# Retention attention with a mixture of experts: whole groups in attention, work moved from VectorE to ScalarE

## The chip, the cores and the metric

One core of one Trainium2 chip. Times are microseconds (us) of device time. Five engines work beside each other, each in the order of its own instruction list, and meet only at semaphores: TensorE (PE; its weight loads are listed as PEld), VectorE (DVE), ScalarE (ACT), GpSimd (POOL) and SyncE (SP), which here only starts DMAs. TensorE writes its products to PSUM, which has 8 banks of 128 x 512 fp32.

## The reference, cut to what matters

x is 2 x 2048 tokens of 128 features; all is fp32. Everything starts from the layer norm of x. Two branches read it, and their results are added to x.

```python
xn = _layernorm(x, axis=-1)
x = x + _L0_attn_ref(xn, ...) + _L0_ffn_ref(xn, ...)
# _L0_attn_ref: 4 layers, 8 heads of 16
Q = _rotate((x @ Wq)...); K = _rotate((x @ Wk)...); V = x @ Wv
att = einsum('bnhd,bmhd->bhnm', Q, K) * Dm       # Dm: gamma_h ** (n - m) for n >= m
Y = einsum('bhnm,bmhd->bnhd', att, V)            # then normalised per head, * gn_s + gn_b
Yr = (swish(xln @ Wg) * Y) @ Wo + X              # xln = layer norm of X
X = gelu(_layer_norm(Yr) @ W1) @ W2 + Yr
# _L0_ffn_ref: 8 experts, each token goes to its best one (capacity 641), gelu MLP 128-512-128
```

## The kernel before

Decay makes attention recurrent: within a piece of 64 tokens (a half chunk) scores are computed as they are, and all that lies earlier enters through a 16 x 16 state per head. A group is 4 chunks of 128 tokens; there are 8 groups in each of 4 layers, so 32 pieces of work, which `run_steps` walks in steps t = -1 to 33. `stages(t)` says what a step does: projection of group t + 1 (s1), attention of t (s2), per-head norm of t - 1 (s3), output product, second layer norm and MLP of t - 2 (s4). All experts are computed in one block before step 1; their rows are scattered to DRAM in steps -1 and 0 by 32 indirect DMAs on GpSimd (`scatter`, L1006), and gathered back one chunk a step.

The order on each engine is written out by hand in its `step` (TensorE L523, ScalarE L663, VectorE L913, GpSimd L1049). Banks 5 to 7 form a ring: `USES` (L242) lists the products that take it in turn, and `free` waits for the reader of the third last one. Banks 0 and 1 hold the scores and half sums of a chunk, bank 2 a chunk's projection (Q, K and V, 384 columns), 3 and 4 the attention output.

Attention goes chunk by chunk (j = 0 to 3). TensorE (`scores`, L474) forms the causal scores of 4 heads a call (64 x 64 tiles, 256 columns: four head-masked copies of Q, `qT[:, par, 0:4]`) and the two half sums K'V. VectorE (`scores`, L847) then does six instructions: `masked` (the state times a block mask, `smask`), `with_half` (state times decay plus the half sum, `state`) and `causal_scores` (`probs`), two of each. TensorE (`values`, L494) multiplies Q by `smask` and then, head by head, V by `probs`, on 64 x 32 tiles, both into the same bank.

Also on VectorE: `rotate` (L880: copy of V into `vpad`, products with the rope tables `rc` and `rs_`), the layer norms' statistics (`ln_stats`, L750: `stats`, `mv`, `ve`) and application (`ln_apply`, L740: `xhat`), the residual additions (`res`), the head-mask products of Q (`qT`), and the norm's two products `ysb` and `zT`. GpSimd computes the reciprocal roots as a power (`rs`, `rstd`) and the last addition of the rotation (`qk`, L1043). ScalarE evacuates products from PSUM and computes Silu and Gelu, which need a table load each time that one follows the other.

In fp32 every call of a product appears as two weight loads and two matmuls in the trace.

## Time and profile before

| | us |
|---|---|
| median of 3 runs (lowest, highest) | 825.52 (824.39, 826.48) |
| profiled execution, its own time | 824.72 |
| its span | 822.9 |
| before the experts (steps -1 and 0) | 0 to about 99 |
| the experts' block | about 99 to 194.5 |
| steps 1 to 30 | 194.5 to about 773 |
| steps 31 to 33 | about 773 to 822.9 |

The busy shares over the span (PE 86%, DVE 80%, ACT 41%, POOL 51%) mix these stages: in the experts' block VectorE is nearly idle, in steps 1 to 30 it and TensorE are both nearly full. The page's 40 slices show it: DVE reads 1 or 2 tenths from slice 5 to 9 and 9 from slice 12 on.

### The profile page before, as it was taken

The page shows a single profiled execution, that of the slowest core. Times are in us where ns is not written, and L with a number is a line of the kernel's source. Part 1 is how long each engine was busy: PE and PEld are TensorE (multiplying, and loading weights), DVE is VectorE, ACT ScalarE, POOL GpSimd, SP SyncE. Part 2 cuts the span into 40 slices and gives each one's busy share as a digit, 9 for nine tenths or more (in the row PEclk, how much of TensorE's full clock was granted, in tenths as well). Part 3 has the DMA queues.
Part 4 walks back from the last instruction along what each step waited for, and adds up shares of the span by engine and source line. Part 5 has one row for each costly group of instructions (what it writes and reads, how often), then busy time and mean ns, then how long its engine had stood idle before and what let it go on. Part 6 is the DMA issues. An engine that isn't in the chain of part 4 may idle for free. (4 is left out here: it accounts for less than half of the span.)

```text
span 822.9 us, 24555 instructions
## 1 busy us (share of the span) xinstructions
PE 711.5 (86%) x10188; PEld 482.0 (59%) x10188; DVE 654.8 (80%) x2454; ACT 339.5 (41%) x558; POOL 417.4 (51%) x336
## 2 busy tenths in 40 slices
PE   1567199998899999999999999999999999999875
PEld 0224167776566666666666666666666666666643
DVE  3767111224999999999999999999999999999853
ACT  1221233333444454554444455444445555444321
POOL 2237501104556655555566666656656555556740
PEclk9777589999999999999999999999999999999978
DMA  9701123330000000000000000000000000000011
GB/s 353 269 17 49 67 84 101 99 93 34 2 5 6 5 10 5 6 6 6 6 5 6 5 6 5 6 5 6 5 6 6 9 5 6 6 5 6 14 47 57
DMA packets 26526, 29.58 MB, mean 36 GB/s; under 512 B 2984, under 2 KB 21424, under 8 KB 25904
## 3 DMA queue, kind: packets, MB, share of 16 engines
q1 hardware_dynamic: 21472, 14.61, 5.9%
q0 software_dynamic: 3072, 6.82, 2.4%
q10 hardware_dynamic: 1872, 6.58, 2.0%
q8 instruction: 81, 1.33, 0.7%
q14 instruction: 29, 0.24, 0.1%
HBM read 18.56 MB, written 9.45 MB: 34 GB/s over the span
## 5 line engine op out<-in xcount | busy, mean ns | idle before, releaser
L997 POOL TENSOR_TENSOR rs<-ve,power 128x4 f32<-128x4 f32 (+1 forms) x68 | 72.8, 1071 | 230.8 <-DVE ve L762 207.1
L997 POOL TENSOR_TENSOR rstd<-vare,power 128x32 f32<-128x32 f32 x32 | 174.1, 5439 | 0.0
L376 PE MATMUL bank<-wqkv_all,xT 128*128 128x384 f32 x256 | 113.0, 524 | 11.7 <-DVE rs_ L717 8.9
L717 DVE TENSOR_TENSOR probs<-bank,cst 128x256 f32<-128x256 f32 x256 | 106.6, 416 | 0.0
L1047 POOL TENSOR_TENSOR qk<-rc,rs_ 128x256 f32<-128x256 f32 x120 | 87.5, 729 | 25.6 <-DVE rs_ L717 19.0
L376 PE MATMUL bank<-qT,kT 64*64 64x256 f32 x1024 | 85.8, 406 | 7.2 <-DVE probs L717 4.2
L743 DVE TENSOR_SCALAR xhat<-res,mv,rs 128x128 f32<-128x128 f32 x256 | 83.1, 395 | 9.8 <-POOL rs L997 9.7
L376 PE MATMUL bank<-x2T,w_all 128*128 128x512 f32 x128 | 74.9, 672 | 6.4 <-ACT x2T L670 6.4
L670 ACT ACTIVATE x2T<-bank,ln_sb 128x512 f32<-128x512 f32 x32 | 24.9, 777 | 128.8 <-PE bank L371 128.8
L863 DVE SCALAR_TENSOR_TENSOR state<-state,cst,bank 128x64 f32<-128x64 f32 x256 | 69.8, 273 | 8.1 <-PE bank L376 6.3
L857 DVE SCALAR_TENSOR_TENSOR smask<-state,cst 128x128 f32<-128x128 f32 x256 | 74.1, 289 | 1.3 <-PE bank L508 1.2
L376 PEld LDWEIGHTS bank<-wqkv_all,xT 128*128 128x128 f32 x256 | 43.5, 192 | 47.7 <-issue 22.6
L376 PEld LDWEIGHTS bank<-qT,kT 64*64 64x64 f32 x1024 | 27.0, 133 | 70.9 <-issue 44.2
L376 PE MATMUL bank<-w_all,hT 128*128 128x128 f32 x512 | 67.3, 275 | 1.1 <-ACT hT L681 1.1
L508 PE MATMUL bank<-probs,vpad 64*32 64x64 f32 x4096 | 63.7, 223 | 0.0
L376 PEld LDWEIGHTS bank<-w_all,hT 128*128 128x128 f32 x512 | 62.0, 192 | 2.6 <-issue 2.6
L684 ACT COPY qT<-bank 128x512 f32<-128x512 f32 x32 | 18.8, 586 | 106.8 <-PE bank L371 106.8
L371 PE MATMUL bank<-cst,xhat 128*128 128x128 f32 x256 | 42.9, 292 | 22.8 <-DVE xhat L743 22.7
L501 PE MATMUL bank<-qT,smask 128*64 128x64 f32 x1024 | 58.3, 235 | 0.0
L501 PEld LDWEIGHTS bank<-qT,smask 128*64 128x64 f32 x1024 | 40.6, 137 | 29.3 <-issue 23.4
L755 DVE BATCH_NORM_STATS2 stats<-res 128x6 f32<-128x128 f32 x256 | 55.5, 278 | 1.1
L371 PE MATMUL bank<-cst,qk 128*128 128x128 f32 x256 | 41.4, 289 | 16.9 <-DVE ysb L961 12.3
(104 smaller groups left out, 1361.3 us busy)
## 6 DMA issues: line engine op xcount, KB each, us to landing
e_room<-in_ew SPq DMA_DIRECT2D x16, 256.0 KB, 3.4
slot_x<-e_hT SPq DMA_DIRECT2D x8, 320.5 KB, 8.4
e_room<-slot_x SPq DMA_DIRECT2D x8, 320.0 KB
slot_y<-e_room POOLq DMA_DIRECT2D x8, 320.0 KB, 4.4
xin<-in_x SPq DMA_DIRECT2D x4, 512.0 KB, 16.2
ropec<-in_rope_c ACTq DMA_DIRECT2D x2, 1024.0 KB, 12.9
ropes<-in_rope_s ACTq DMA_DIRECT2D x2, 1024.0 KB, 15.0
out<-xin SPq DMA_DIRECT2D x8, 256.0 KB, 3.0
```

Of the source, the lines that this page charges most:

```text
L371: mm = pe.transpose(dst, src, ident[0:src.shape[0], 0:src.shape[0]])
L376: return pe.matmul(dst, lhsT, rhs, start=start, stop=stop)
L501: pe.matmul(bank[4 - a][c, cols(j, HP)], smask[:, (2 * j + a) % 4, c], qT[:, par, 4, P * j + HP * a:P * j + HP * a + HP], start=True, stop ...
L508: last = pe.matmul(bank[4 - a][r:r + 32, cols(j, HP)], vpad[halves[a], par, j, cols(h, 32)], probs[halves[a], j % 2, h // 4, cols(h % 4, H ...
L670: act.activation(x2T[:, :], ring_bank("t2")[:, :], ACT.Identity, bias=ln_sb[:, 1:2], scale=ln_sb[:, 0:1]).then_inc(x2T_ready, 1)
L717: return nc.vector.tensor_tensor(out, a, b, op)
L743: last = nc.vector.tensor_scalar(dst[:, j, :], x[:, j, :], mv[:, j, 0:1], rs[:, j:j + 1], ALU.subtract, ALU.mult)
L755: last = nc.vector.bn_stats(st[:, j, :], x[:, j, :])
L857: return nc.vector.scalar_tensor_tensor(out=smask[:, (2 * j + a) % 4, :].rearrange("p (c v) -> p c v", c=2), in0=state[:, a, :].unsqueeze( ...
L863: return nc.vector.scalar_tensor_tensor(out=state[:, 1 - a, :], in0=state[:, a, :], scalar=decay, in1=bank[a][:, 4 * HP:5 * HP], op0=ALU.m ...
L997: return nc.gpsimd.tensor_tensor(out, v, power[:, 0:v.shape[1]], ALU.pow)
L1047: nc.gpsimd.tensor_tensor(qk[:, 1 - par, j, :], rc[:, j % 2, :], rs_[:, j % 2, :], ALU.add).then_inc(qk_ready[j], 1)
```

## The change

- Attention works on a group at once. Scores are formed by row group r (two heads, 32 partitions) for all 4 chunks: 32 calls on 32 x 64 tiles with 128 columns (only two head-masked copies of Q), one PSUM bank per r. `causal_scores` becomes four instructions of 512 elements.
- The half sums of a group go to two banks (32 calls on 64 x 32 tiles with 32 columns); ScalarE copies them to `halfsums`, and VectorE turns them into all 8 states by one `tensor_tensor_scan` of 32 x 9 elements. `smask` is one product of 1024 elements.
- ScalarE takes over the application of both layer norms (4 instructions each, as scale and bias, for which GpSimd computes minus mean times reciprocal root) and the V copy, which is one instruction on a bank that holds V alone.
- The gate is g (1 + tanh(g/2)): ScalarE computes the tanh, VectorE the product; `wo` is halved once.
- The product with W2 and its addition move from step t - 2's place to t - 3 (`sh`), so there is one more step, t = 34. Six banks are given out by a list (`BANK_USES`: name, bank, offset of the step, semaphore that frees it) in a new order of TensorE's work.
- Projection writes Q and K (256 columns) into a bank of its own per chunk. `rstd` is computed in two halves around the second layer norm's root. All 32 chunks are gathered one a step, and no output waits for step 32.
- Parameters and rope tables are loaded on SP's queue behind x; before, ScalarE's queue loaded them beside it.

Of the diff, the new state of what matters (removed lines are left out, the body of a step is moved to the left):

```diff
--- before
+++ after
...
+        BANK_USES = [
+("var", 1, -1, vare_ready), ("wo", 7, -2, attn_added), ("w2", 1, -3, ffn_added), ("t1", 0, 1, xT_ready),
+("s0", 2, 0, probs_ready[0]), ("s1", 5, 0, probs_ready[1]), ("s2", 6, 0, probs_ready[2]),
+("s3", 7, 0, probs_ready[3]), ("v", 1, 1, v_ready), ("p0", 0, 1, qkv_read[0]), ("p1", 2, 1, qkv_read[1]),
+("g", 1, 1, gate_ready), ("t2", 5, -2, x2T_ready), ("p2", 6, 1, qkv_read[2]), ("p3", 7, 1, qkv_read[3]),
+("w1a", 1, -2, ha_ready), ("w1b", 0, -2, hb_ready), ("rt", 7, -1, z1_ready), ("tq", 2, 1, qa_ready),
+("tk", 5, 1, kT_ready), ("kv0", 6, 1, kv_read), ("kv1", 0, 1, kv_read),
         ]
...
         def _(sp):
+sp.dma_start(xin[:, cols(0, 8), :], x_dram[:, cols(0, 8), :]).then_inc(d_x[0], 16)
+sp.dma_start(cst[:], consts).then_inc(d_const, 16)
+for k in range(1, 4):
     sp.dma_start(xin[:, cols(k, 8), :], x_dram[:, cols(k, 8), :]).then_inc(d_x[k], 16)
+sp.dma_start(wqkv_all[:], wqkv).then_inc(d_params, 16)
+sp.wait_ge(d_x[3], 16)
+for dst, src in ((wg_all, wg), (b1_sb, eb1), (gn_sb, gn)):
+    sp.dma_start(dst[:], src).then_inc(d_params, 16)
+for k in range(2):
+    rows = cols(k, SCH // 2)
+    sp.dma_start(ropec[:, rows, :], rope_c[:, rows, :]).then_inc(d_rope[k], 16)
+    sp.dma_start(ropes[:, rows, :], rope_s[:, rows, :]).then_inc(d_rope[k], 16)
+    if k == 0:
+        for dst, src in ((wo_all, wo), (w1_all, w1), (w2_all, w2)):
+            sp.dma_start(dst[:], src).then_inc(d_params, 16)
...
+def project(t, j):
+    free(f"p{j}", t)
+    mm(place(f"p{j}")[:, 0:2 * P], xT[:, cols(j)],
+       row(wqkv_all, layer_of(t + 1))[:, :, 0:2 * P]).then_inc(qkv_psum[j], 1)
...
+def scores(par, r):
+    rows = cols(r, 32)
+    for j in range(GC):
         for a in range(2):
+            c = cols(2 * j + a, HP)
+            last = pe.matmul(place(f"s{r}")[halves[a], cols(j)], kT[rows, par, c], qT[rows, par, 0:2, c],
+                             start=True, stop=True, tile_position=(32 * r, HP * a))
+    return last
+def earlier(par):
+    for i in range(SUBS):
+        last = pe.matmul(y_bank(i % 2)[:, cols(i // 2, HP)], smask[:, i, :], qT[:, par, 2, cols(i, HP)],
+                         start=i < 2, stop=False, skip_group_check=True)
+    return last
+def values(par, r):
+    for j in range(GC):
+        for m in range(2):
+            for a in range(2):
+                last = pe.matmul(y_bank(a)[cols(r, 32), cols(j, HP)],
+                                 vpad[halves[a], par, j, cols(2 * r + m, 32)],
+                                 probs[halves[a], r, cols(2 * j + m, HP)], start=False, stop=m == 1,
+                                 tile_position=(HP * a, 32 * r), skip_group_check=True)
+    return last
+def sums(par, a):
+    for j in range(GC):
+        for r in range(4):
+            last = pe.matmul(place(f"kv{a}")[cols(r, 32), cols(j, 32)],
+                             qk[halves[a], j, P + 32 * r:P + 32 * r + 32],
+                             padded_heads(vpad[halves[a], par, j, cols(r, HP)]),
+                             start=True, stop=True, tile_position=(HP * a, 32 * r))
+    return last
...
+    sp_, sa, sg, sf, sh = stages(t)
+    if sg:
+        free("var", t)
+        pe.wait_ge(y_ready, n(-1))
+        for j in range(GC):
+            last = mm(place("var")[:, cols(j, H)], ysq[:, cols(j)], blockmean)
+        last.then_inc(var_psum, 1)
+    if sf:
+        free("wo", t)
+        pe.wait_ge(zT_ready, n(-2))
+        for j in range(GC):
+            last = mm(place("wo")[:, cols(j)], zT[:, cols(j)], row(wo_all, layer_of(t - 2)))
+        last.then_inc(wo_psum, 1)
+    if sh:
+        free("w2", t)
+        pe.wait_ge(ha_ready, n(-3))
+        pe.wait_ge(hb_ready, n(-3))
+        wl = row(w2_all, layer_of(t - 3))
+        for j in range(GC):
+            for k in range(2):
+                last = mm(place("w2")[:, cols(j)], hT[:, k, cols(j)], wl[:, :, cols(k)], k == 0, k == 1)
+        last.then_inc(w2_psum, 1)
+    if sp_:
+        free("t1", t)
         pe.wait_ge(xhat_ready, n(1))
         transposes("t1", lambda j: xhat[:, j, :], t1_psum)
+    if sa:
+        pe.wait_ge(kT_ready, n(0))
+        pe.wait_ge(qb_ready, n(0))
+        for r in range(4):
+            free(f"s{r}", t)
+            scores(par, r).then_inc(scores_psum[r], 1)
+    if sp_:
         if t == -1:
             pe.wait_ge(d_params, PARAMS)
+            pe.wait_ge(v_centred, 1)
+        free("v", t)
         pe.wait_ge(xT_ready, n(1))
+        for j in range(GC):
+            last = mm(place("v")[:, cols(j)], xT[:, cols(j)],
+                      row(wqkv_all, layer_of(t + 1))[:, :, 2 * P:3 * P])
+        last.then_inc(v_psum, 1)
+        project(t, 0)
+        project(t, 1)
+        free("g", t)
+        mm(place("g")[:, :], wg_all[:, layer_of(t + 1), :], xT[:, :]).then_inc(g_psum, 1)
+    if t == -1:
+        ranks()
+    if sf:
+        free("t2", t)
         pe.wait_ge(x2hat_ready, n(-2))
         transposes("t2", lambda j: xhat2[:, j, :], t2_psum)
+    if sp_:
+        project(t, 2)
+        project(t, 3)
+    if sa:
+        need(pe, y_ready, n(-1))
+        pe.wait_ge(smask_ready, n(0))
+        earlier(par).then_inc(inter_done, 1)
+        for r in range(4):
+            pe.wait_ge(probs_ready[r], n(0))
+            last = values(par, r)
+        last.then_inc(av_done, 1)
+    if sf:
+        free("w1a", t)
         pe.wait_ge(x2T_ready, n(-2))
+        mm(place("w1a")[:, :], w1_all[:, layer_of(t - 2), 0:P], x2T[:, :]).then_inc(w1a_psum, 1)
+        free("w1b", t)
+        mm(place("w1b")[:, :], w1_all[:, layer_of(t - 2), P:2 * P], x2T[:, :]).then_inc(w1b_psum, 1)
+    if sg:
+        free("rt", t)
         pe.wait_ge(rstdx_ready, n(-1))
         transposes("rt", lambda j: rstdx[:, cols(j)], rt_psum)
+    if sp_:
         for j in range(GC):
             pe.wait_ge(qk_ready[j], n(1))
+        free("tq", t)
+        transposes("tq", lambda j: qk[:, j, 0:P], tq_psum)
+        free("tk", t)
+        transposes("tk", lambda j: qk[:, j, P:2 * P], tk_psum)
+        free("kv0", t)
+        pe.wait_ge(v_ready, n(1))
+        sums(1 - par, 0)
+        free("kv1", t)
+        sums(1 - par, 1).then_inc(kv_psum, 1)
...
+def normalise(i, rs, nmr, dst, done):
+    x = group_rows(res, i)
+    for j in range(GC):
+        last = act.activation(row(dst, j), row(x, j), ACT.Identity, bias=nmr[:, j:j + 1],
+                              scale=rs[:, j:j + 1])
+    last.then_inc(done, 1)
...
+    sp_, sa, sg, sf, sh = stages(t)
+    if sp_:
+        act.wait_ge(t1_psum, n(1))
+        need(act, g_psum, n(0))
+        act.activation(xT[:, :], place("t1")[:, :], ACT.Identity, bias=ln_sb[:, 1:2],
+                       scale=ln_sb[:, 0:1]).then_inc(xT_ready, 1)
+        if t == -1:
+            act.wait_ge(cleared, 3)
+        act.wait_ge(v_psum, n(1))
+        need(act, av_done, n(-1))
+        act.copy(padded_heads(vpad[:, 1 - par].rearrange("p j c -> p (j c)")),
+                 place("v")[:, :].rearrange("p (r w d) -> p r w d", w=2, d=DH)).then_inc(v_ready, 1)
+    if sf:
+        act.wait_ge(ln2_rstd, n(-2))
+        need(act, t2_psum, n(-3))
+        normalise(t - 2, rs2, nmr2, xhat2, x2hat_ready)
+    if sp_:
         act.wait_ge(g_psum, n(1))
+        need(act, gate_ready, n(0))
+        act.activation(tanhT[:, :], place("g")[:, :], ACT.Tanh, scale=0.5).then_inc(tanh_ready, 1)
+    if sf:
         act.wait_ge(t2_psum, n(-2))
+        need(act, w1b_psum, n(-3))
+        act.activation(x2T[:, :], place("t2")[:, :], ACT.Identity, bias=ln_sb[:, 1:2],
                        scale=ln_sb[:, 0:1]).then_inc(x2T_ready, 1)
+    if sg:
         act.wait_ge(rstd_ready, n(-1))
+        need(act, rt_psum, n(-2))
...
+    if sp_:
+        act.wait_ge(tq_psum, n(1))
+        need(act, inter_done, n(-1))
+        act.copy(qT[:, 1 - par, 2, :], place("tq")[:, :]).then_inc(q_ready, 1)
+        act.activation(qT[:, 1 - par, 0, :], place("tq")[:, :], ACT.Copy,
+                       scale=cst[:, HEADMASK:HEADMASK + 1]).then_inc(qa_ready, 1)
+        act.wait_ge(tk_psum, n(1))
+        act.copy(kT[:, 1 - par, :], place("tk")[:, :]).then_inc(kT_ready, 1)
+        act.wait_ge(kv_psum, n(1))
+        need(act, scanned, n(0))
+        first = group_of(t + 1) % GC == 0
+        act.copy(halfsums[:, :, 0], nothing[:, :] if first else state[:, :, SUBS])
+        for a in range(2):
+            last = act.copy(halfsums[:, :, 1 + a:1 + SUBS:2].rearrange("p v j -> p j v"),
+                            place(f"kv{a}")[:, 0:P].rearrange("p (j v) -> p j v", v=32))
+        last.then_inc(kv_read, 1)
+    if t + 2 < STEPS:
+        apply1(t, n)
...
+def causal_scores(t, n, r):
+    dve.wait_ge(scores_psum[r], n(0))
+    need(dve, av_done, n(-1))
+    tt(probs[:, r].rearrange("p (v n) -> p v n", n=HP), place(f"s{r}")[:, :].rearrange("p (v n) -> p v n", n=HP),
+       causal.unsqueeze(1).to_broadcast([P, SUBS, HP]), ALU.mult).then_inc(probs_ready[r], 1)
...
+    sp_, sa, sg, sf, sh = stages(t)
+    if sg:
+        dve.wait_ge(var_psum, n(-1))
+        need(dve, rstd_ready, n(-2))
+        nc.vector.tensor_scalar(vare[:, :], place("var")[:, 0:GC * H], EPS, None,
+                                ALU.add).then_inc(vare_ready, 1)
+    if sa:
+        dve.wait_ge(kv_read, n(0))
+        nc.vector.tensor_tensor_scan(flat(state), cst[:, CHAIN:CHAIN + 32 * (SUBS + 1)], flat(halfsums), 0.0,
+                                     ALU.mult, ALU.add).then_inc(scanned, 1)
+    if sf:
         dve.wait_ge(wo_psum, n(-2))
         x = group_rows(res, t - 2)
+        tt(x, x, place("wo")[:, :].rearrange("p (j d) -> p j d", d=D), ALU.add).then_inc(attn_added, 1)
+        dve.wait_ge(attn_added, n(-2))
         ln_stats(t - 2, ln2, n(-2))
+    if sh:
+        x = group_rows(res, t - 3)
...
+        dve.wait_ge(w2_psum, n(-3))
+        tt(x, x, place("w2")[:, :].rearrange("p (j d) -> p j d", d=D), ALU.add).then_inc(ffn_added, 1)
+    if sa:
+        dve.wait_ge(scanned, n(0))
+        need(dve, inter_done, n(-1))
+        tt(smask[:].rearrange("p i (r v) -> p i r v", v=32),
+           state[:, :, 0:SUBS].rearrange("p v i -> p i v").unsqueeze(2).to_broadcast([P, SUBS, 4, 32]),
+           blockdec.rearrange("p (r v) -> p r v", v=32).unsqueeze(1).to_broadcast([P, SUBS, 4, 32]),
+           ALU.mult).then_inc(smask_ready, 1)
+        for r in range(4):
+            causal_scores(t, n, r)
+    if sp_:
         rotate(t, par, n, 0)
         rotate(t, par, n, 1)
+        dve.wait_ge(tanh_ready, n(1))
+        nc.vector.scalar_tensor_tensor(out=row(gateT, (t + 1) % 4), in0=tanhT[:, :].unsqueeze(1), scalar=1.0,
+                                       in1=place("g")[:, :].unsqueeze(1), op0=ALU.add,
+                                       op1=ALU.mult).then_inc(gate_ready, 1)
+        rotate(t, par, n, 2)
+        rotate(t, par, n, 3)
+    if t + 2 < STEPS:
         ln_stats(t + 2, ln1, n(2))
+    c = t - 1 - EXPERTS_AT
+    if 0 <= c < NCH:
+        dve.wait_ge(d_gather[c % 2], 16 * (c // 2 + 1))
...
+    if sg:
         dve.wait_ge(rt_psum, n(-1))
         l = layer_of(t - 1)
...
+    if sp_:
         dve.wait_ge(q_ready, n(1))
+        nc.vector.tensor_scalar(qT[:, 1 - par, 1, :], qT[:, 1 - par, 2, :],
+                                cst[:, HEADMASK + 1:HEADMASK + 2], None, ALU.mult).then_inc(qb_ready, 1)
...
+def scales(value, which):
+    nmu, ve, rs, nmr, var_done, root_done, done, applied = which
+    pool.wait_ge(var_done, value)
+    need(pool, applied, value - 1)
+    reciprocal_root(rs[:, :], ve[:, :]).then_inc(root_done, 1)
+    pool.wait_ge(root_done, value)
+    nc.gpsimd.tensor_tensor(nmr[:, :], nmu[:, :], rs[:, :], ALU.mult).then_inc(done, 1)
...
     scatter(t, 0)
+    if sg:
         pool.wait_ge(vare_ready, n(-1))
+        need(pool, rstdx_ready, n(-2))
+        reciprocal_root(rstd[:, 0:16], vare[:, 0:16])
+    if sf:
+        scales(n(-2), ln2)
+    if sg:
+        reciprocal_root(rstd[:, 16:32], vare[:, 16:32]).then_inc(rstd_ready, 1)
     scatter(t, 1)
+    if sp_:
+        for j in range(GC):
+            rotated(t, par, n, j)
     if t + 2 < STEPS:
+        scales(n(2), ln1)
     scatter(t, 2)
...
     scatter(t, 3)
...
```

## Rows read from the trace of the kernel before

**Rows 1.** The windows view, one step: busy us per engine, granted clock.
```profile
499.60:518.84 19.24, 18.17 (x301) 12.40 (x300) 18.89 (x72) 9.49 (x15) 11.61 (x9) 1.00 0.02 6
```
**Rows 2.** The chain of waits, in order of time: start us, us, what.
```profile
718.65 0.70 DVE res L717
719.37 0.88 DVE stats L755 x4
720.28 0.39 DVE mv L759 x4
...
721.81 0.20 DVE smask L857
722.01 0.19 DVE state L863
722.20 0.34 DVE probs L717
...
723.44 0.85 DVE xhat L743 x3
```
**Rows 3.** Timeline of TensorE within that step: start us, duration, operation.
```profile
501.87 0.45 PE L501 MATMUL bank<-qT,smask 128*64 128x64 f32 x8
502.25 0.49 PE L508 MATMUL bank<-probs,vpad 64*32 64x64 f32 x32
502.68 0.66 PE L376 MATMUL bank<-qT,kT 64*64 64x256 f32 x8
503.16 0.29 PE L376 MATMUL bank<-vpad,qk 64*64 64x64 f32 x8
503.39 0.65 PE L371 MATMUL bank<-cst,xhat 128*128 128x128 f32 x4
503.88 1.06 PE L376 MATMUL bank<-wo_all,zT 128*128 128x128 f32 x8
504.87 0.64 PE L376 MATMUL bank<-cst,ysq 128*64 128x8 f32 x16
505.43 0.91 PE L376 MATMUL bank<-wqkv_all,xT 128*128 128x384 f32 x2
506.18 1.02 PE L376 MATMUL bank<-xT,wg_all 128*128 128x512 f32 x2
507.13 0.66 PE L376 MATMUL bank<-qT,kT 64*64 64x256 f32 x8
```
**Rows 4.** Groups by form, 300 to 760 us: busy us, mean ns, idle before.
```profile
L997 POOL TENSOR_TENSOR rstd<-vare,power 128x32 f32<-128x32 f32 x24 | 130.5, 5439 | 0.0
...
L997 POOL TENSOR_TENSOR rs<-ve,power 128x4 f32<-128x4 f32 x48 | 49.5, 1031 | 151.0 <-DVE ve L762 151.0
...
L696 ACT COPY ysb<-bank 128x256 f32<-128x256 f32 x48 | 18.0, 376 | 14.9 <-PE bank L508 14.9
L670 ACT ACTIVATE x2T<-bank,ln_sb 128x512 f32<-128x512 f32 x23 | 17.9, 777 | 85.6 <-PE bank L371 85.6
...
L686 ACT COPY kT<-bank 128x512 f32<-128x512 f32 x24 | 14.1, 586 | 11.7 <-PE bank L371 11.7
```
**Rows 5.** Timeline of the start; the number in brackets is the idle time before.
```profile
11.98 1.64 DVE L730 BATCH_NORM_STATS2 stats<-xin 128x6 f32<-128x128 f32 x8 [4.78 <-DMA xin<-in_x]
...
24.87 1.64 DVE L730 BATCH_NORM_STATS2 stats<-xin 128x6 f32<-128x128 f32 x8 [8.32 <-DMA xin<-in_x]
...
45.25 0.42 DVE L792 TENSOR_REDUCE g_max<-bank 128x32 f32<-128x256 f32 x1 [3.78 <-PE bank L371]
...
48.07 1.83 PE L376 MATMUL bank<-e_room,cst 128*128 128x256 f32 x4
...
50.01 0.69 DVE L802 TENSOR_TENSOR_SCAN e_room<-cst,bank 128x256 f32<-128x256 f32 x1 [1.37 <-PE bank L376]
...
54.00 1.20 POOL L1015 DMA_INDIRECT slot_x<-res,slots  x1 [15.43 <-DVE slots L813]
...
98.95 0.38 SPq L340 DMA_DIRECT2D e_room<-slot_x  x1
```

496 lines of the change are left out of this document (125 added, 371 removed).

## The prediction

> **What bounds the kernel now.** I read four views in this order. The stretches come first: step t = 17 of the order loop lasts 19.24 us, in which VectorE is busy 18.89 us and TensorE 18.17 us at full granted clock (1.00, 2.4 GHz), while ScalarE has 9.5 and GpSimd 11.6 [rows 1]. The body is t = 1 to 30 (the steps on either side of the experts' block and the last three are not full), 30 steps of 19.24. Then the chain of waits [rows 2]: it runs from one VectorE instruction into the next, with no engine named between them, so each duration printed there is start to start. VectorE sets the period. Third, TensorE in order of time [rows 3]. The difference of two starts is what a group occupies; by that a step's TensorE work is about 17.9 us and only 1.3 us are waits. So TensorE is a second bound close under the first, and a change that relieves VectorE alone can win 1.3 us per step, no more. Fourth, single prices on ScalarE and GpSimd [rows 4], and the start and end [rows 5].
>
> **VectorE.** Prices start to start from [rows 2]. Out per step: 8 `smask` of 0.20, 8 `state` of 0.19, 8 `probs` of 0.34, 8 applications of layer norm (0.85 for three, so 2.25), 4 V copies (128 elements like `smask`, 0.20) and two of three mask products (about 0.40 each): 1.6 + 1.52 + 2.72 + 2.25 + 0.8 + 0.8 = 9.7. In: the slope is 1.04 ns an element (0.20 for 128 wide, and the 512-wide addition at 0.70 with its wait). Four causal products of 512 at 0.60 = 2.4; one `smask` of 1024 at 0.20 + 896 x 1.04 ns = 1.13; the scan over 288 elements: the scan of 256 took 0.69 where a plain instruction of 256 takes 0.34 start to start [rows 5, 2], so 0.78 with its slope (bounds 0.5 and 1.0); the gate's product 0.66; two small instructions for minus the mean 0.16 in all. Sum 5.1. Net -4.6: VectorE needs 14.6 us a step. It stops being the bound, and what is late next is TensorE.
>
> **TensorE.** In its new order, per step. Variance: 8 passes with 128-column weights; four transposes (4 passes of that weight) occupy 0.49, so 0.95 (bound below 0.56, today's price for 16 narrow ones). `wo` 0.99, `w2` twice that, 1.95; each transposed group 0.49, five of them 2.45. Projection: one 512-column product occupies 0.95, a 384-column one 0.75; V as 4 products of 128 like `wo` 0.97, Q and K four times 256 columns at 0.45 = 1.8 (today 3.0 for all); gate 0.95, `w1` 1.9. Inter-chunk product: 8 calls with full 128-column weights and 64 moving columns; bounds 1.52 (four times today's 0.38) and 1.98 (16 passes as in `wo`), I take 1.75. Half sums: 32 calls of 32 columns on eight tiles; today 0.23 a chunk, 0.9 a step; 32 columns are half of that work per tile, I take 0.5 (bounds 0.4 and 0.9).
> That leaves the two products that the change reshapes, and they decide the case. One column costs 0.95/512 = 1.86 ns on one tile. Today a chunk's four score products of 256 columns lie on four tiles and occupy 0.48, which is 256 x 1.86: all four run together. The 16 calls of `values` (32 passes) come two heads to a column group; one after another they would need 16 x 64 x 1.86 = 1.9, and they occupy 0.43 [rows 3]. So a later call on a free tile passes earlier ones that wait for a busy tile, over at least the eight passes that belong to one column group. In the new kernel scores are 32 calls of 128 columns, row group by row group, two tiles at a time: 4 x 128 x 1.86 = 0.95 per row group. If the four groups run beside each other it is 0.95 + 0.15 = 1.1, if one after another 3.8. `values` gets the same two ends: 8 x 64 x 1.86 = 0.95 per row group, 1.1 to 3.8, but now 32 passes stand in front of the next row group. The nearest row is near the parallel end; I take 1.35 for scores (today 1.94) and 1.7 for values (today 1.72).
> Sum: 0.95 + 0.99 + 1.95 + 2.45 + 0.97 + 1.8 + 0.95 + 1.9 + 1.75 + 0.5 + 1.35 + 1.7 = 17.25 us.
> On the order of matmuls, rows first: the 0.43 us above. The Trainium skill ("TensorE: Matmul & The Clock Gate", Part 3) says that matmuls start and end in strict program order and that only weight loads are pulled ahead, in a queue of 64. By that rule scores and values would take 3.8 each; by the row they take 1.1 or little more. The row decides for my sum, and the rule is weighed as a rival.
>
> **Waits in the new step**, laid out by hand from 0 = TensorE's start on the variance. `wo` ends 1.95, its result is seen at 2.1. VectorE: addition to 2.8, statistics 0.88 + 0.39 + 0.3 [rows 2] to 4.4; the addition of `w2` to 5.05, `smask` to 6.2, the four causal products 6.8, 7.4, 8.0, 8.6. GpSimd: half of `rstd` (0.42 + 16 x 0.157 = 2.9, from 5.44 for 32 and 1.03 for 4 [rows 4]) ends before 4.4, then `rs2` 1.03 and one tiny product (bounds 0.1 and 0.45) with a semaphore, 5.9. TensorE: `w2` to 3.9, t1 to 4.4, scores to 5.75, V to 6.7, p0 and p1 to 7.6, gate to 8.55. ScalarE: V copy from 6.85 (0.59) to 7.4, then four applications of layer norm: 0.777 at 512 and 0.82 ns an element (0.586 less 0.376 over 256) give 0.46 for 128, about 0.36 start to start, together 1.55, so x2hat stands at 9.0. The transposes t2 start at 9.05: TensorE waits 0.5. The causal product that frees p1's bank is over at 6.8, before p1; the normal path of g (V copy 7.4) costs nothing. Then p2, p3 10.5, inter 12.2, values 13.9, w1 15.8, rt 16.3, tq and tk 17.3, sums 17.8. VectorE idles from about 13.6 to 16.4 for rt and ends zT at 17.9, before `wo` of the next step asks (18.7). ScalarE finishes `kv_read` near 19.1, that is 1.3 into the next step, just when VectorE wants to scan; its four applications for the step after end near 20.7, and t1 asks at 21.7. ScalarE's work sums to 12 us, GpSimd's to 13. Period 17.8 us, 1.44 less than now. Should tanh keep a step's two table loads, ScalarE's slack of 5.8 us has to hold them; they fall where it waits for TensorE: no change.
> 30 steps x 1.44 = **43 us less**.
>
> **Start.** Today x arrives behind the parameters: VectorE waits 4.78 us for the second quarter and 8.32 us for the third, logits are there at 45.25, the scan of ranks runs at 50.01 and the first of 32 scatters goes at 54.00 [rows 5]. GpSimd issues them in one stream, and the experts' rows are asked for when the last has landed, at 98.95, so all that lies before the experts moves with the first scatter. With only x and the constants ahead both waits go: 13.1 us, logits at 32. The rank products then come later than now: V, p0, p1 and the gate stand before them, 1536 columns where it is 384 today. The rank products themselves took 1.83 us for 512 columns, 3.57 ns a column, twice the 1.86 of the body (half clock), so 1152 more columns cost 4.1 (2.1 at full clock). First scatter at 54.0 - 13.1 + 4.1 = 45, or 43. The zero writes to DRAM that the scatters wait for now stand last on SP's queue behind every load; no row prices that. If they land 6 us behind slots, 3 us are left; if cover holds and the clock is full, 13. **10 us less** (bounds 3 and 13).
>
> **End.** One more step, t = 34, but it only holds `w2` of the last group, which stood in t = 33. The chain rstd - rt - wo - norm - w1 - w2 is as long as before but for two tiny GpSimd products and norm on ScalarE instead of VectorE: +1 (bounds -3 and +3). The final merges and additions lay beside it already.
>
> **Sum.** The profiled execution took 824.72, and the median shown is 825.52, 0.8 above it: 824.72 - 43 - 10 + 1 + 0.8 = **773.5**, predicted 774.
>
> **Rivals.**
> (a) The packed products lose their packing in part: TensorE's queue can hold only a few passes of one tile before it blocks the tiles behind it. The present `values` proves no more than three waiting passes per tile. With just that, scores' eight passes per tile let the next row group in after four (0.48 us): 3 x 0.48 + 0.95 + 0.15 = 2.5; values' sixteen after twelve (0.71): 3 x 0.71 + 1.1 = 3.2. The step becomes 17.8 + 1.15 + 1.5 = 20.45, 30 x 1.21 = 36 us slower, less the start's 10: **about 852**. It decides from scores + values above 4.5 us a step (they are 3.05 in my sum; 19.24 is reached at 4.5, and the start moves the point to 4.85). For it: the new order puts all calls of one tile pair in a row. Against: nothing waits today that shows such a block. In strict program order both take 3.8, the step 22.35, 30 x 3.1 - 9 = 84 slower: about **910**; this is where that rule of the Trainium skill would end.
> (b) The packing holds but costs what it costs today (1.94 + 1.72 + 0.9, that is 1.0 above my sum): step 18.8, 30 x 0.44 = 13, with start and end 22 less: **about 803**. For it: each tile's work is what it was, and the passes get shorter. Against: [rows 3] hold a gap at each change of tile shape, of which a step now has six instead of some fifteen.
> (c) The body comes as forecast and the start gives nothing, because the zero writes land late: **about 783**.
>
> **Chances.** Forecast with its own spread of 758 to 792 (which holds c): 0.57. (b), 792 to 818: 0.25. (a) and strict order: 0.15. About the time of before: 0.03. Range for 8 in 10: 757 to 820. A difference of 0.3% (2.5 us) is about what this kernel's timing can tell from none. Faster 0.83, same 0.02, slower 0.15.
>
> **What would show it.** The period in the windows view: 17.8, with VectorE busy near 14.5 and TensorE near 17. TensorE's timeline: scores' 64 passes starting over 1.35 us and values' 128 over 1.7; 2.5 and 3.2 would be (a). TensorE waiting on x2hat by ScalarE for about 0.5, and VectorE's longest wait on the transposes of rstdx. First scatter at 43 to 47 and rows asked for at 88 to 92. The forecast is wrong if TensorE's waits exceed 1.5 us a step or if those two products take over 4.5 us together.

## The result, and the profile after

The changed kernel takes 858.6 us (median of 4 runs, 858.2 to 859.7) and the kernel before, on the same chip, 825.0 (824.0 to 826.5). The ratio is 1.041, with a 95% interval of 1.039 to 1.043. It is slower by 4%, and the forecast was 774 us, with 757 to 820 as its range. The profiled execution has a span of 857.9 us, 35.0 more than before.

The first view is again the stretches, for one step of the body: the step of t = 21, from TensorE's variance products to those of the next step. The columns are the length, the busy us of TensorE, its weight loads, VectorE, ScalarE and GpSimd, and then the granted clock.

```profile
596.95:617.37 20.42, 19.91 (x354) 17.00 (x346) 14.85 (x44) 10.72 (x26) 13.91 (x12) 1.00 0.02 6
```

Where [rows 1] had 19.24 with VectorE at 18.89, the step now has 20.42 with VectorE at 14.85 and TensorE at 19.91. VectorE was relieved as forecast (14.6), the bound moved to TensorE as forecast, and TensorE needs 2.7 us more than its sum said (19.91 against 17.25). The chain of waits of the same step (start, us, what) says the same in another way; where [rows 2] ran through VectorE, all but 1.7 us and a few issue gaps is TensorE.

```profile
601.23 2.52 PE bank L491 x64
603.75 1.10 PE bank L391 x8
...
605.35 1.66 ACT xhat L656 x4
...
607.77 0.87 PE bank L391 x4
608.64 1.73 PE bank L498 x16
610.37 3.13 PE bank L507 x128
613.50 1.91 PE bank L391 x4
```

L491 is the scores product and L507 the values product. TensorE in order of time, to be held against [rows 3]; as there, the difference of two starts is what a group occupies:

```profile
596.95 1.06 PE L391 MATMUL bank<-cst,ysq 128*128 128x8 f32 x8
597.86 1.14 PE L391 MATMUL bank<-wo_all,zT 128*128 128x128 f32 x8
598.84 1.95 PE L391 MATMUL bank<-w_all,hT 128*128 128x128 f32 x16
...
601.15 2.59 PE L491 MATMUL bank<-qT,kT 32*64 32x128 f32 x64
603.67 2.02 PE L391 MATMUL bank<-wqkv_all,xT 128*128 128x128 f32 x12
...
607.14 0.63 PE L386 MATMUL bank<-cst,xhat 128*128 128x128 f32 x4 [0.51 <-ACT xhat L656]
...
610.30 3.20 PE L507 MATMUL bank<-probs,vpad 64*32 64x64 f32 x128
613.43 1.98 PE L391 MATMUL bank<-x2T,w_all 128*128 128x512 f32 x4
...
616.66 0.76 PE L517 MATMUL bank<-vpad,qk 64*32 64x32 f32 x64
```

Variance 0.91 (forecast 0.95), `wo` 0.98 (0.99), `w2` 1.78 (1.95), V with p0 and p1 1.87 (1.87), the inter-chunk product 1.83 (1.75), `w1` 1.82 (1.9), the half sums 0.69 (0.5), and the wait for x2hat 0.51 (0.5). But scores occupy 601.15 to 603.67, 2.52 us, where 1.35 was taken, and values 610.30 to 613.43, 3.13 us, where 1.7 was. Together they take 2.6 us more than was taken for them, the whole difference between 17.8 and 20.42. By stages, against the kernel before: the first product of step 1 goes at 189.40 instead of 194.58 (-5.2); from there to the first product of step 31 at 800.92 it is 611.5 instead of 579.0 (+32.5); from there to the end 57.0 instead of 49.4 (+7.6).

### The profile page after: what moved, and what is told of

It is laid out like the page before. It is cut to its first block, busy times and chain, and to the rows that moved or that the text cites. A ratio compares the mean times of both kernels' runs of the same rounds, so it can differ in the third digit from the quotient of the medians.

```text
span 857.9 us, 27901 instructions
## 1 busy us (share of the span) xinstructions
PE 771.9 (90%) x11724; PEld 640.0 (75%) x11724; DVE 529.9 (62%) x1524; ACT 387.3 (45%) x884; POOL 487.8 (57%) x436
## 4 chain that ended last, share of the span: by engine, by line
PE 75%; ACT 7%; issue 7%; POOL 6%; DVE 4%; DMA 1%; SPq 0%; POOLq 0%; ACTq 0%; DVEq 0%
PE bank L391 38%; PE bank L507 11%; PE bank L386 9%; PE bank L491 8%; PE bank L498 6%; ACT xhat L656 6%; POOL slot_x L1001 3%; PE bank L517 2%; POOL rstd L973 1%; POOL rs L973 1%; DMA xin<-in_x 1%; POOL nmr L986 0%; DVE res L755 0%; DVE stats L780 0%; DVE stats L762 0%
## 5 line engine op out<-in xcount | busy, mean ns | idle before, releaser
L973 POOL TENSOR_TENSOR rstd<-vare,power 128x16 f32<-128x16 f32 x64 | 201.3, 3145 | 132.3 <-DVE vare L899 128.7
L656 ACT ACTIVATE xhat<-res,nmr,rs 128x128 f32<-128x128 f32 x256 | 105.5, 494 | 30.1 <-POOL nmr L986 30.1
L391 PE MATMUL bank<-wqkv_all,xT 128*128 128x256 f32 (+1 forms) x512 | 105.4, 351 | 1.1 <-ACT xT L674 1.0
L507 PE MATMUL bank<-probs,vpad 64*32 64x64 f32 x4096 | 103.6, 219 | 0.0
L507 PEld LDWEIGHTS bank<-probs,vpad 64*32 64x32 f32 x4096 | 98.4, 107 | 2.2
L491 PE MATMUL bank<-qT,kT 32*64 32x128 f32 x2048 | 86.3, 281 | 0.0
L491 PEld LDWEIGHTS bank<-qT,kT 32*64 32x64 f32 x2048 | 78.1, 135 | 5.5 <-issue 5.4
L749 DVE TENSOR_TENSOR probs<-bank,cst 128x512 f32<-128x512 f32 x128 | 80.0, 700 | 2.5 <-PE bank L491 2.5
L498 PEld LDWEIGHTS bank<-qT,smask 128*128 128x128 f32 x512 | 63.8, 196 | 1.6
L749 DVE TENSOR_TENSOR smask<-state,cst 128x1024 f32<-128x1024 f32 x32 | 64.2, 2006 | 0.1
L498 PE MATMUL bank<-qT,smask 128*128 128x64 f32 x512 | 62.2, 276 | 0.0
```

The lines of the kernel that those rows point to most:

```text
L391: return pe.matmul(dst, lhsT, rhs, start=start, stop=stop)
L491: last = pe.matmul(place(f"s{r}")[halves[a], cols(j)], kT[rows, par, c], qT[rows, par, 0:2, c], start=True, stop=True, tile_position=(32 * ...
L498: last = pe.matmul(y_bank(i % 2)[:, cols(i // 2, HP)], smask[:, i, :], qT[:, par, 2, cols(i, HP)], start=i < 2, stop=False, skip_group_che ...
L507: last = pe.matmul(y_bank(a)[cols(r, 32), cols(j, HP)], vpad[halves[a], par, j, cols(2 * r + m, 32)], probs[halves[a], r, cols(2 * j + m, ...
L656: last = act.activation(row(dst, j), row(x, j), ACT.Identity, bias=nmr[:, j:j + 1], scale=rs[:, j:j + 1])
L749: return nc.vector.tensor_tensor(out, a, b, op)
```

## The experiments

Theory T, formed from these two sizes: a tile of TensorE takes a few passes that wait (three, beside the one that runs); the next call to the same tile then holds up all later calls, those to free tiles too. This is rival (a) of the prediction. A pass is one of the two matmuls that a call becomes in the trace. Against Theory T stand rival S (passes on these small tiles are dearer, in whatever order) and rival W (the waits of other engines matter, not the length of the products).

### The order of calls, and nothing else

`e1_both` changes both products, `e2_scores` and `e3_values` one each. `turns(n, run)` cuts 0 to n - 1 into ranges of `run`, here of one; `js` are chunks, and `ks` are pairs of chunk and head (k = 2 j + m), in each of which two calls go to the tiles of the two halves.

```diff
-    for r in range(4):
-        free(f"s{r}", t)
-        scores(par, r).then_inc(scores_psum[r], 1)
+    for js in turns(GC, 1):
+        for r in range(4):
+            if js[0] == 0:
+                free(f"s{r}", t)
+            last = scores(par, r, js)
+            if js[-1] == GC - 1:
+                last.then_inc(scores_psum[r], 1)
...
-    for r in range(4):
-        pe.wait_ge(probs_ready[r], n(0))
-        last = values(par, r)
+    for ks in turns(2 * GC, 1):
+        for r in range(4):
+            if ks[0] == 0:
+                pe.wait_ge(probs_ready[r], n(0))
+            last = values(par, r, ks)
     last.then_inc(av_done, 1)
```

> The changed kernel with its two packed products in another order of calls and nothing else: scores run over the chunks outermost and the four row groups innermost, values over the eight (chunk, head) pairs outermost and the four column groups innermost, so that no two calls in a row go to the same tile. Theory T (a tile takes about four passes, one running and three waiting, and a fifth holds up every later call, on other tiles too): scores fall from 2.52 us a step to about 1.1, values from 3.13 to about 1.2. Part of the gain of scores meets the next wait (p1's bank is free only after the first causal product, which ends 2.6 us after VectorE starts smask), so the step goes from 20.42 to 17.3 to 17.8 us, and 30 steps give 80 to 90 us: 765 to 780 us in all, which is below the kernel before too. Rival S (passes on small tiles are simply dearer with these shapes, for their number or for the banks they write): the same passes in another order cost the same, 858 us. Rival W (the order matters, but what TensorE gains turns up whole as waits for VectorE and ScalarE): scores and values short, waits longer, total above 840.

Measured: 777.3 us (ratio to the kernel before 0.941, 0.938 to 0.943). One step (stretches, then TensorE's timeline):

```profile
523.26:540.72 17.46, 16.78 (x354) 13.98 (x347) 14.83 (x43) 10.67 (x26) 13.67 (x13) 1.00 0.03 7
```
```profile
527.46 1.21 PE L491 MATMUL bank<-qT,kT 32*64 32x128 f32 x64
528.60 1.59 PE L391 MATMUL bank<-wqkv_all,xT 128*128 128x128 f32 x10
530.88 0.70 PE L391 MATMUL bank<-wqkv_all,xT 128*128 128x256 f32 x2 [0.68 <-DVE probs L758]
...
535.40 1.48 PE L510 MATMUL bank<-probs,vpad 64*32 64x64 f32 x128
536.81 1.98 PE L391 MATMUL bank<-x2T,w_all 128*128 128x512 f32 x4
```

The same 64 passes of scores occupy 1.14 us instead of 2.52, and the same 128 of values 1.41 instead of 3.13. No pass was removed or made smaller, so S falls. Banks don't explain it either: in scores the new order also changes the PSUM bank with every second call, but values write the same two banks in both orders and gain more. Of the 3.1 us a step, a wait of p1 for the first causal product takes back 0.68 and the wait for x2hat goes, so 2.96 are left in this step (2.8 in the mean of steps 2 to 30, 17.70 against 20.46); W holds for the 0.68, about a fifth, no more.

> The changed kernel with the order of calls changed in scores only (chunks outermost, row groups innermost). Theory T: scores 1.1 instead of 2.52 us, values still 3.13; of the 1.4 us about 0.5 goes to a wait of p1 for the first causal product, so 0.9 us a step, 30 steps, about 830 us. Rival S: no change, 858 us. Rival W: scores short but the step still above 20.2 us, 852 us or more.

Measured: 824.9 us (ratio 0.998, 0.996 to 1.000), mean step 19.34.

> The changed kernel with the order of calls changed in values only (chunk and head outermost, column groups innermost; all four causal products are waited for ahead of it, which end 3.7 us before values start today). Theory T: values 1.2 instead of 3.13 us, scores still 2.52; nothing waits in between, so 1.9 us a step, 30 steps, about 801 us. Rival S: no change, 858 us. Rival W: values short, step above 20 us, 846 us or more.

Measured: 805.2 us (ratio 0.975, 0.972 to 0.978), mean step 18.65. Scores' order is worth 1.1 us a step (0.9 expected) and values' 1.8 (1.9 expected), and the two together account for the 2.8 of `e1_both` within 0.2. With either of the two long orders undone alone the kernel is no slower than before.

### How many passes a tile lets wait

> The changed kernel with another length of run in each step: in values 8, 6, 4, 3, 2 or 1 calls (two passes each) go to one pair of tiles before the next pair has its turn, by t mod 6; in scores 4, 3, 2 or 1 calls, by t mod 4. Read from TensorE's timeline, not from the total. Theory T with three waiting passes: a visit of k passes lets the next pair in after k - 4 of them. Values, 0.0595 us a round plus about 0.1: runs of 8 calls 52 rounds, 3.1 us; 6 calls 40 rounds, 2.4; 4 calls 36 rounds, 2.2; 3 calls 24 rounds, 1.5; 2 calls and 1 call 16 rounds, 1.1 both. Scores, 0.119 us a round plus 0.15: 4 calls 2.5 us; 3 calls 14 rounds, 1.8; 2 calls and 1 call 8 rounds, 1.1 both. If one pass could wait instead of three (k - 2), 2 calls would be dearer than 1 by 14 x 0.0595 = 0.8 us in values. If a visit cost a fixed change-over instead, the time would fall with fewer visits: 1 call a visit dearest. Rival S: 3.1 and 2.5 in every step. Total by T some 795 us, by S 858.

```diff
-    for js in turns(GC, 1):
+    for js in turns(GC, (4, 3, 2, 1)[t % 4]):
...
-    for ks in turns(2 * GC, 1):
+    for ks in turns(2 * GC, (8, 6, 4, 3, 2, 1)[t % 6]):
```

TensorE's timeline, steps 2 to 7; the printed length is 0.07 longer than what the group occupies:

```profile
209.29 1.49 PE L491 MATMUL bank<-qT,kT 32*64 32x128 f32 x64
218.25 2.46 PE L510 MATMUL bank<-probs,vpad 64*32 64x64 f32 x128
229.01 1.21 PE L491 MATMUL bank<-qT,kT 32*64 32x128 f32 x64
237.28 1.94 PE L510 MATMUL bank<-probs,vpad 64*32 64x64 f32 x128
247.26 2.59 PE L491 MATMUL bank<-qT,kT 32*64 32x128 f32 x64
256.41 1.80 PE L510 MATMUL bank<-probs,vpad 64*32 64x64 f32 x128
266.25 1.94 PE L491 MATMUL bank<-qT,kT 32*64 32x128 f32 x64
274.74 1.48 PE L510 MATMUL bank<-probs,vpad 64*32 64x64 f32 x128
...
292.31 3.21 PE L510 MATMUL bank<-probs,vpad 64*32 64x64 f32 x128
...
311.76 2.63 PE L510 MATMUL bank<-probs,vpad 64*32 64x64 f32 x128
```

| calls in a row | 8 | 6 | 4 | 3 | 2 | 1 |
|---|---|---|---|---|---|---|
| values, theory T | 3.1 | 2.4 | 2.2 | 1.5 | 1.1 | 1.1 |
| values, measured | 3.14 | 2.57 | 2.39 | 1.87 | 1.73 | 1.41 |
| scores, theory T | | | 2.5 | 1.8 | 1.1 | 1.1 |
| scores, measured | | | 2.52 | 1.87 | 1.42 | 1.14 |

For the long runs T is within 0.2 us, and a visit is the dearer the longer it is, so it is no change-over cost. For short runs T is too low: values never come under 1.41 us, which is 11 ns for each of its 128 passes, and a run of 2 calls costs 0.3 more than single calls in both products, where three waiting passes would give no difference. A single waiting pass would give 0.8 in values, so that isn't it either. Nor need the number of columns set the 11 ns: the half sums' 64 passes have half the columns of values and occupy 0.69 us, 10.8 ns each.

The long runs give the depth d, the passes a tile has taken when it begins to block. By length, an estimate: at the 0.0595 us a round of the expectation and 0.1 beside them, 3 x (16 - d) + 16 rounds for the 3.14 us of 8 calls give d = 4.3, and 7 x (8 - d) + 8 rounds for the 2.39 us of 4 calls give 3.6; T has 4. The single starts in the changed kernel's trace say it more directly. In the values at 610.30 a pair of passes starts about every 0.056 us and nothing else does, until the 13th pair, 0.694 us after the first; 0.006 us behind it further passes begin to start between the pairs, for the length of four pairs, and then one rhythm is left again. In the scores at 601.15 the same happens behind the fifth pair (0.488 and 0.494). In both, four pairs of the eight or sixteen are left, one starting and three waiting. The trace doesn't name the tile of a start; that the ones in between are the next pair of tiles is read from the rhythm. So long runs block, and by a depth of four; whether it is the matmul or its weight load that has no place to wait is not shown, and what sets the price of runs of two calls is open. The total was 808.4 us in one execution (795 expected). Runs of 2 calls are also what the kernel before does, and 1.73 a step is four times the 0.43 of [rows 3].

### The start

`f1_ranks` is `e1_both` with this edit:

```diff
     if sp_:
         if t == -1:
+            ranks()
             pe.wait_ge(d_params, PARAMS)
             pe.wait_ge(v_centred, 1)
         free("v", t)
...
-    if t == -1:
-        ranks()
     if sf:
         free("t2", t)
```

> e1_both (both packed products interleaved, 777.3 us) with the two rank products moved ahead of V, p0, p1 and the gate product in the first step, where they wait only for the one-hot mask (done at 35.6 us) and run while TensorE waits for xT. Theory Q: the late first scatter (47.80 us in the changed kernel) comes from the 3.75 + 1.25 us of products that stand before the ranks at half clock; the ranks end near 38.8, the scan runs at 38.9 instead of 43.83, the first scatter goes at 42.9, the experts' rows are asked for near 89.7 instead of 94.6, total 772.5 us (-4.9). Rival Z (the zero writes to DRAM, which stand last on SP's queue, set the first scatter once slots are earlier): scan at 38.9, but the first scatter stays at 45 us or later, total 775 or more. Rival: GpSimd's stream of scatters is not what the experts wait for, no change at all.

The start of the changed kernel (timeline of several engines), against [rows 5]:

```profile
32.83 0.42 DVE L817 TENSOR_REDUCE g_max<-bank 128x32 f32<-128x256 f32 x1 [5.18 <-PE bank L386]
...
37.89 3.75 PE L391 MATMUL bank<-wqkv_all,xT 128*128 128x128 f32 x12 [1.02 <-ACT xT L674]
...
42.69 1.03 PE L391 MATMUL bank<-e_room,cst 128*128 128x256 f32 x4
...
43.83 0.69 DVE L827 TENSOR_TENSOR_SCAN e_room<-cst,bank 128x256 f32<-128x256 f32 x1 [7.61 <-PE bank L391]
...
47.80 1.28 POOL L1001 DMA_INDIRECT slot_x<-res,slots  x1 [20.70 <-DVE slots L838]
...
94.61 0.38 SPq L358 DMA_DIRECT2D e_room<-slot_x  x1
```

and that of `f1_ranks`:

```profile
38.41 0.69 DVE L835 TENSOR_TENSOR_SCAN e_room<-cst,bank 128x256 f32<-128x256 f32 x1 [2.48 <-PE bank L391]
...
42.39 1.28 POOL L1009 DMA_INDIRECT slot_x<-res,slots  x1 [15.18 <-DVE slots L846]
```

Measured: 771.6 us (ratio 0.936 against 0.941, by which it is 4.4 us; the intervals just overlap). In the traces the first scatter goes at 42.39 where `e1_both` has 46.71, and the first product of step 1 at 184.88 where it has 188.07. The rank products did stand 5 us behind V, p0, p1 and the gate product, and the zero writes set nothing down to 42.4 us.

### smask: its place, and its price

`f2_late` puts the causal products ahead of smask on VectorE:

```diff
     need(dve, inter_done, n(-1))
+    for r in range(4):
+        causal_scores(t, n, r)
     tt(smask[:].rearrange("p i (r v) -> p i r v", v=32),
     ...
        ALU.mult).then_inc(smask_ready, 1)
-    for r in range(4):
-        causal_scores(t, n, r)
```

> e1_both with VectorE's smask product behind the four causal products instead of ahead of them. In e1_both TensorE waits 0.68 us a step for the first causal product (p1's bank), which stands behind 2.0 us of smask; and GpSimd's tiny product nmr (0.20 us when alone) takes 1.1 us, ending with smask. Theory C: with the causal products first the 0.68 us wait goes, nmr takes 0.2 us, and a wait of about 0.4 us for x2hat (ScalarE's apply behind the V copy) takes part of its place; smask ends at about the time at which the inter-chunk product asks. Step 17.46 to about 17.15, 30 steps, -9 us: 768. Rival: smask is then late for the inter-chunk product by more than 0.7 us, and the step is as long or longer, 777 or more. On nmr: if VectorE's smask is what holds it up, it is 0.2 us now; if it is only the place in GpSimd's queue, it stays at 1.1.

Measured: 774.1 us (ratio 0.939 against 0.941), mean step 17.56 against 17.70. The wait of p1 went, and 0.51 us for x2hat came in its place: V's copy is then what ScalarE has to do first. The step is 0.14 us shorter and not 0.3; in the total the medians differ by 3 us instead of the 9 expected, and the intervals of the ratios overlap (0.938 to 0.943, 0.936 to 0.943). GpSimd's product nmr shows the other effect. In `e1_both` (timeline; GpSimd's rows, then VectorE's):

```profile
528.04 1.00 POOL L982 TENSOR_TENSOR rs<-ve,power 128x4 f32<-128x4 f32 x1
529.12 1.10 POOL L995 TENSOR_TENSOR nmr<-nmu,rs 128x4 f32<-128x4 f32 x1
```
```profile
528.21 2.02 DVE L758 TENSOR_TENSOR smask<-state,cst 128x1024 f32<-128x1024 f32 x1
```

and in `f2_late`:

```profile
529.48 0.20 POOL L995 TENSOR_TENSOR nmr<-nmu,rs 128x4 f32<-128x4 f32 x1
529.63 2.90 POOL L982 TENSOR_TENSOR rstd<-vare,power 128x16 f32<-128x16 f32 x1
...
531.44 2.01 DVE L758 TENSOR_TENSOR smask<-state,cst 128x1024 f32<-128x1024 f32 x1
```

A product of four elements lasts 1.10 us and ends at 530.22, within 0.01 us of smask (530.23); when smask comes later it lasts 0.20. The Trainium skill ("SBUF — State Buffer", Summary: rules for kernel authors) says that when VectorE has two SBUF inputs and a GpSimd operation reads SBUF, the second of them to issue is fully blocked until the first is done. The trace agrees for nmr, which comes second. It doesn't for smask where smask comes second: in `f2_late` it starts inside GpSimd's rstd (529.63 to 532.53) and takes the 2.01 us that it takes elsewhere. Here smask is the only long product of VectorE with both inputs in SBUF that falls on nmr.

Three kernels take smask's price of 2.01 us apart (1.13 in the forecast). The first operand and, in `f3_inner`, the order of all three change. `h1_plain` reads the wrong elements of state, so its output is not the kernel's; it is there for the price alone:

```diff
-    tt(smask[:].rearrange("p i (r v) -> p i r v", v=32),
-       state[:, :, 0:SUBS].rearrange("p v i -> p i v").unsqueeze(2).to_broadcast([P, SUBS, 4, 32]),
f3_inner:
+    tt(smask[:].rearrange("p i (r v) -> p r v i", v=32),
+       state[:, :, 0:SUBS].unsqueeze(1).to_broadcast([P, 4, 32, SUBS]),
f4_split, for each i of SUBS:
+    tt(smask[:, i, :].rearrange("p (r v) -> p r v", v=32),
+       state[:, :, i].unsqueeze(1).to_broadcast([P, 4, 32]),
h1_plain:
+       flat(state)[:, 0:32 * SUBS].rearrange("p (i v) -> p i v", v=32).unsqueeze(2).to_broadcast([P, SUBS, 4, 32]),
```

> e1_both with smask's product walking its arrays in another order: the eight sub-chunks innermost, so state is read in steps of 4 bytes and smask written in steps of 512 bytes; today state is read in steps of 36 bytes and smask written in steps of 4. The same 1024 elements. Priced at 1.13 us in the forecast, 2.01 measured. If the wide step of the read costs the difference, about 1.1 us now; if a wide step on either side costs it, 2.0 again; if the four-dimensional pattern or the broadcasts cost it, 2.0 again. With 1.1 the wait of p1 goes as well, and the step is about 16.8 to 17.1 us.

> e1_both with smask as eight products of 128 elements each instead of one of 1024, each with the same steps of 36 bytes in the read. If 128 elements cost what they cost in the kernel before (0.20 us start to start), 1.6 us in all, less than the 2.01 of the one instruction; if the price is per element of this read, 0.25 to 0.27 each, 2.0 to 2.1 in all.

> e1_both with smask's product reading state as it lies in memory, 32 elements in a row for each sub-chunk, instead of one in nine: the numbers read are not the right ones, all else is the same (1024 elements, four times the same 32 for each sub-chunk, the same write). It measures the price alone. If the wide steps of the read set the price of 2.01 us (and the wide steps of the write the 1.94 of f3_inner), about 1.1 to 1.2 us now, which is what the forecast put in; if the number of elements, the repeated reads or the four dimensions set it, 1.9 to 2.0 again. With 1.1 the wait of p1 (0.68 us a step) goes and one for x2hat of up to 0.5 comes.

The rows of smask's tile (ns min/median/max of one instruction), of `f3_inner`, `f4_split` and `h1_plain`; for `f4_split`, whose instructions overlap, also the timeline's row of all eight:

```profile
L758 DVE TENSOR_TENSOR smask<-state,cst x2: 1943/1944/1945, 525.4 to 543.1; 128x1024 f32<-128x1024 f32 x2
```
```profile
L758 DVE TENSOR_TENSOR smask<-state,cst x16: 376/383/390, 532.7 to 552.8; 128x128 f32<-128x128 f32 x16
```
```profile
532.68 2.41 DVE L758 TENSOR_TENSOR smask<-state,cst 128x128 f32<-128x128 f32 x8
```
```profile
L758 DVE TENSOR_TENSOR smask<-state,cst x3: 1217/1218/1218, 522.9 to 557.6; 128x1024 f32<-128x1024 f32 x3
```

Read in rows of 32 the product costs 1.22 us, as forecast to 0.1. Steps of 36 bytes in the read, the only thing that differs between `e1_both` and `h1_plain`, cost 0.8 more. `f3_inner`, with steps of 512 bytes in the write, costs 0.7 more than `h1_plain`; it also walks all three arrays eight elements at a time, so that the write alone costs this is likely and not shown. Eight instructions of 128 with the read of 36 bytes take 2.4 us in all. The one execution of each took 771.5, 784.4 and 766.7 us. The Trainium skill ("SBUF — State Buffer", Door 1: The DMA port swizzle) says that SBUF is read in lines of 16 bytes and each access that moves to a new line pays; the direction agrees with 2.01 us in steps of 36 bytes against 1.22 in rows.

### The end

> e1_both with the second layer norm of the last three groups applied by VectorE (subtract the mean, times rs, as in the kernel before) and not by ScalarE with GpSimd's product nmr. In e1_both the end, from the variance products of step 31 to the end of the span, takes 55.4 us, in the kernel before 49.4 from its last scores, in the changed kernel 57.0. Theory E: the apply stands on the chain of the last three steps, where nothing runs beside it; there it costs 2.3 us in step 31 (nmr held up by smask, then 1.65 us on ScalarE, against 1.1 on VectorE as soon as rs is there) and 0.9 in each of the next two: the end takes 51.3 us, total 773. Rival: the chain is set by rstd (3.4 and 2.9 us of GpSimd ahead of rs and behind it) and by half clock, the end stays at 55 us and the total at 777.

```diff
-    if sf:                                    # ScalarE, ahead of normalise(t - 2, ...)
+    if sf and t < STEPS - 1:
...
+    if sf and t >= STEPS - 1:                 # VectorE, behind the addition of w2
+        dve.wait_ge(ln2_rs, n(-2))
+        need(dve, t2_psum, n(-3))
+        x = group_rows(res, t - 2)
+        for j in range(GC):
+            last = nc.vector.tensor_scalar(xhat2[:, j, :], x[:, j, :], mv2[:, j, 0:1], rs2[:, j:j + 1],
+                                           ALU.subtract, ALU.mult)
+        last.then_inc(x2hat_ready, 1)
```

Measured: 774.2 us against 777.3 (ratio 0.941 in both, so the total can't tell them apart); in the traces the end takes 53.9 us instead of 55.4 (51.3 expected). TensorE's timeline of `i_tail`:

```profile
725.69 1.11 PE L386 MATMUL bank<-cst,xhat 128*128 128x128 f32 x4 [5.23 <-DVE probs L758]
...
742.74 0.97 PE L386 MATMUL bank<-cst,xhat 128*128 128x128 f32 x4 [3.37 <-DVE xhat L934]
```

In steps 32 and 33 the transposes come 0.8 us sooner after `wo`, as Theory E says (0.9). In step 31 they come 0.7 us later (9.3 us behind `wo` against 8.6): their bank is freed by a causal product, and that now stands behind x2hat and smask on VectorE. So the apply explains 0.8 us of each of the two last steps, and in step 31 one wait took the place of another. What TensorE's clock does behind such a wait is seen in the changed kernel's own stretches (columns as above):

```profile
804.68:811.29 6.61, 3.47 (x69) 3.25 (x69) 6.46 (x14) 1.65 (x4) 6.53 (x4) 0.92 0.13 40
811.29:818.93 7.64, 7.64 (x146) 7.43 (x145) 0.00 (x0) 1.28 (x2) 1.37 (x3) 0.62 0.04 11
```

After 3.1 us of waiting for x2hat the granted clock averages 0.62, mostly its lower level of 1.2 GHz, and inter-chunk and values products take 7.64 us where step 21 takes 4.96. But the kernel before pays for its waits in the end in the same way. The whole end, of the kernel before and of the changed one:

```profile
773.53:822.90 49.37, 32.12 (x360) 21.21 (x360) 27.32 (x88) 9.35 (x19) 16.66 (x8) 0.79 0.17 49
```
```profile
800.92:857.90 56.98, 37.07 (x351) 29.55 (x344) 21.38 (x58) 14.27 (x32) 20.49 (x14) 0.79 0.07 22
```

The mean granted clock is 0.79 in both, so the clock is a cost of the end and no reason why it became longer.

### What paid, put together

`g1_best` is `f2_late` with the edit of `f1_ranks` and this one:

```diff
+    project(t, 2)
     free("g", t)
...
-    project(t, 2)
     project(t, 3)
```

> All that the runs so far showed to pay, on the changed kernel: both packed products interleaved, ranks ahead of V in the first step, smask behind the causal products, and p2 ahead of the gate product (new). In f2_late TensorE waits 0.51 us a step for x2hat, after the gate product; p2 needs only the third causal product, which ends before p1 does, so that its 0.43 us fit in front of the gate product and cover most of that wait. Expected: x2hat wait 0.1 us or none, step 0.4 us shorter than in f2_late, 30 steps, -12; the ranks -5: 774 - 5.5 - 12 = 757 us. Rival: another wait is right behind (smask for the inter-chunk product, which VectorE ends 0.4 us before it is asked for in f2_late, or the transposes of qk), so that only the ranks' 5 us come: 768.

Measured: 767.9 us (ratio 0.930, 0.927 to 0.932). The rival was right for all but a little: the wait for x2hat shrank to 0.1, but the inter-chunk product then waited 0.2 for smask, and the step is 17.36 with TensorE busy for 17.24.

> g1_best (767.9 us) with two more parts: the second layer norm of the last three groups on VectorE as in i_tail, and one ScalarE copy a step (256 elements, while it waits for the transposes t1) that puts state in the order in which smask reads it, so that smask reads rows of 32 elements in a row as in h1_plain. Expected: the copy takes 0.4 to 0.6 us on an idle ScalarE, smask 1.22 us instead of 2.01, the inter-chunk product waits no more (0.2 us a step in g1_best), 30 steps, -6; the end 3 to 4 us shorter, since in i_tail the transposes of step 31 waited for a causal product behind smask, which now stands ahead of it: 758 us. Rival: the step is TensorE's own work (17.35 us in g1_best with some 0.3 of waits), so smask's price makes no difference and only the end's 3 us come: 765.

```diff
     sp_, sa, sg, sf, sh = stages(t)           # ScalarE
+    if sa:
+        act.wait_ge(scanned, n(0))
+        need(act, smask_ready, n(-1))
+        act.copy(stateT[:, :, :], state[:, :, 0:SUBS].rearrange("p v i -> p i v")).then_inc(turned, 1)
```

Measured: 751.4 us (ratio 0.911, 0.908 to 0.913), 73.6 us or 9% under the kernel before. One step, and VectorE's smask in it:

```profile
506.60:523.59 16.99, 16.99 (x355) 14.04 (x347) 14.06 (x43) 11.32 (x28) 12.28 (x13) 1.00 0.03 8
```
```profile
514.35 1.21 DVE L762 TENSOR_TENSOR smask<-stateT,cst 128x1024 f32<-128x1024 f32 x1
```

TensorE is busy for all of the 16.99 us: nothing waits any more, and the next gain in the body has to come out of its own work. The expectation (758) was too careful: the regular steps lost 0.4 us and not 0.2, and the end is 52.9 us. The first product of step 1 also came 3.2 us sooner than in `g1_best` (182.10 and 185.33), for which the edit gives no reason.

## Why the prediction was wrong, step by step

- **VectorE's need** of 14.6 us a step: 14.85. Right in the sum, in part by luck: smask was 0.9 too low in it, and the other terms together 0.7 too high, which of them is not taken apart. That it stops being the bound and its longest wait is for the transposes of rstdx: right.
- **TensorE's sum**: every term for the full-size products is within 0.2 us. The step that failed is the price of scores and values, 1.35 and 1.7 us taken out of bounds of 1.1 to 3.8, on the premise that a call to a free tile passes those that wait for a busy one; they measured 2.52 and 3.13, because a tile takes only three waiting passes and the fourth holds up the rest. The choice was made "by the nearest row", and the nearest row, 0.43 us for a chunk's values, had at most four passes in a row on one tile. The new order has 8 and 16. The row could show that short runs pass each other and nothing about long ones; rival (a) said so, with 2.5 and 3.2, a step of 20.45 and 852 us in all. The measured step is 20.42. It was given less than 0.15, for the reason that "nothing waits today that shows such a block", which is no evidence where nothing today could have shown it.
- **The strict order of matmuls** of the Trainium skill ("TensorE: Matmul & The Clock Gate", Part 3), which would have given 3.8 for each product and 910 us, was dismissed as a size, and rightly: 2.52 and 3.13 lie between free passing and strict order, and where the trace has passes of the next pair of tiles start between the last ones of the pair before, they are not in program order. As a warning it pointed the right way: calls to one tile in a row do hold up the others.
- **The waits in the new step** (0.5 us for x2hat, no other): right to 0.01 in the changed kernel, though both ends of it came about 1 us later than laid out: ScalarE's V copy and TensorE's gate product stand behind the same slow scores. One was hidden by these: p1 behind the first causal product, which shows as soon as scores are fast (0.68 us in `e1_both`) and is gone when smask costs 1.22 us (`h1_plain`).
- **smask at 1.13 us**: 2.01. The slope was taken from rows in which the reads lie in a row. In the body of the changed kernel this cost nothing, since TensorE was the bound.
- **Start, -10 us (bounds 3 and 13)**: -5.2. Logits at 32.83 were forecast at 32. The first scatter came at 47.80 and not at 45, because the rank products had to wait for xT as well (37.89) and then for 4.8 us of other products, where 4.1 us more than before were counted in all; `f1_ranks` shows that this order cost it 4.3 us. GpSimd's scatters then took 1.9 us more than before, from the first to the request for rows (46.8 against 45.0). That part of the stream was not taken apart.
- **End, +1 us (bounds -3 and +3)**: +7.6, outside its bounds. The chain was named rightly (GpSimd's tiny products and norm on ScalarE) and under-priced. Two parts are shown by runs: 0.8 us in each of two steps for the apply (`i_tail`), and 1.6 for the slow order of the packed products (55.4 in `e1_both`, which is still 6.0 over the kernel before). In the trace nmr, held up by smask in step 31, takes 1.69 us instead of 0.20; no run shows what that is worth. At least 3 us stay open.
- **The slower side** got 0.15 and was right. Had scores and values kept their two ends and each end been asked what it means for the sign, 4.5 us for the pair was the turning point, well inside the bounds of 2.2 to 7.6.

With the two terms as `e1_both` has them (1.14 and 1.41) the forecast's period of 17.8 would have been 17.3; the kernel with that order took 17.46, and 777 us in all. So the 774 us fit the kernel with its calls in turns, in part by misses in start and end that such an agreement hides, and not the kernel that was made.

## What to carry to other kernels

Where small products are packed on tiles of TensorE, let the calls go round the tiles, one call each, and not tile by tile: here the same passes cost 1.1 against 2.5 us and 1.4 against 3.1 us by order alone. Before a row is used as the price of a reordered group, ask how long its runs on one resource are, and keep both ends of the bound where the new runs are longer. A price per element of VectorE holds only for the same steps in memory (here 1.22 us with reads and writes in rows, 2.01 with reads in steps of 36 bytes, 1.94 with writes in steps of 512), and a small strided copy on an idle engine can be worth it.

## What the runs showed of the hardware that I had not expected

- A run of 16 passes on each tile of a pair lets the next pair start after 12 of them (0.69 us), a run of 8 after 4: 3.13 us for 128 passes that take 1.41 in turns. Even in turns they come out at 11 ns each, and runs of two calls take 0.3 us a group more than single calls.
- GpSimd's product of 4 elements a partition takes 0.20 us alone and up to 1.7 us while VectorE runs a long product with both inputs in SBUF; it ends when that one does (530.22 and 530.23). With that product split into eight, as in `f4_split`, it took 0.34. VectorE's product isn't held up in turn when it starts inside a GpSimd one (2.01 us in `f2_late`).
- Behind a wait of 3.1 us on TensorE, products that take 4.96 us at full clock took 7.64, at a granted clock of 0.62: 2.7 us on top of the wait.
